# Joining the softmax denominators of four groups into one reciprocal, and placing the tasks of the later turns anew among their units

## The chip, the cores and the metric

The kernel runs on the 8 cores of one Trainium2 chip. Each core works on 4 of the 32 images, and no core waits for another. A time is the device time, in microseconds (us), of the slowest core. A core has TensorE (PE, matrix products and transposes), VectorE (DVE), ScalarE (ACT), GpSimd (POOL) and SyncE (SP), which here only issues DMAs.

## The reference, cut to what matters

```python
x = x + conv3x3(sign(group_norm(x)), sign(w))       # x: (32, 64, 64, 32), a group is one channel
y = group_norm(x)
x1 = windowed_attention(y[..., :16])                # windows of 8 x 8, 4 heads, 64 tokens each
x2 = abs(irfft2(spectral_filter(rfft2(y[..., 16:])))) # amplitude and phase scaled and shifted by channel
x = x + concat(x1, x2) @ proj_w.T + proj_b
# attention: softmax(q k^T / 2 + pos) v, with q, k, v = linear(window)
```

What the change touches is the softmax of the attention: exp(score - max) is multiplied with v and, beside it, with ones, so that the same product gives the sums of the exponentials, the denominators. Each result is later multiplied with the reciprocal of its denominator.

## The kernel before, in words

An image is a chain of stages: load, transpose, sign convolution with residual, statistics, normalisation; then the spectral branch (row transform, column transform, amplitude and phase, inverse transforms) and the attention branch; then the output product and the store. The attention takes an image in 16 *units* (CH = 16) of 16 head-and-window blocks. A unit is: scores on PE (`scores`, L655 adds the position term by a transpose, L658 the products of q and k), row maximum and difference on DVE (`find_max` L1289, `less_max` L1298), exponential on ACT (L895), four transposes on PE (`turn_probs`, L666, into the single bank t_ps), copy on ACT (L901), product with v and ones on PE (`weigh`, L677). The transposes come two units behind, the product three. Four units are a *group* (GRP = 4), so an image has four groups (NGRP). When a group is through, ACT takes its even heads (`even_heads`, L919) and DVE the odd ones (`odd_heads`, L1306) into att_u, group e at unit 4e + 7, which for the last group is unit 3 of the next turn.

Rows 0 to 15 of each 32 partitions of att_u hold values for groups 0 and 1 and denominators for groups 2 and 3; rows 16 to 31 the other way round. A denominator stands alike in all rows of its head block. Before, DVE joins two groups (`add_sums`, one L1313 and one L1314: pair 0 is groups 0 and 2, pair 1 is groups 1 and 3), takes the reciprocals in two halves (`invert_sums`, L1321), swaps the 16-row halves (`divide`, a shuffle L1326) and multiplies both groups (L1331).

The program runs a ramp (image 0 up to its first scores, image 1 up to its normalisation) and then five *turns*: turn(prev, cur, nxt, nx2) has the 16 units of image cur, the output of image prev, the transforms of nxt and the front stages of nx2. I call them turn 0, 1, 2, 3 by cur, and the last one, which has no units of its own, the tail. Each engine has its own table in `turn`: run(place, unit, image, step) puts a step into a unit, at the place *first* (before the unit's own work), *side* (in the middle) or *last* (behind it). at(a, b, c) picks a for turn 0, b for turns 1 and 2, c for turn 3 and the tail. The order on each engine is then fixed, and the engines meet only by semaphores. An instruction that waits holds all behind it on its engine. In the PE table a unit is: first, scores of the next unit, transposes, side, weigh, last.

Three places matter beside the division. The operands q and k are split into three bfloat16 parts and masked by DVE (`blocks`, L1232, part 0 from ACT's copy `first_part`, parts 1 and 2 from POOL's `other_parts`); SP then stores each part to HBM (L441) when it is ready and, behind all three stores, issues ten loads qk_op<-qk_rows (L382, L384, L385) for the scores of the next image; `scores` of that image's unit 0 waits for all of them. `take_spectrum` (L1244 to L1248) frees the second accumulator bank for PE, which `conv(nx2, 1)` (L530, L534) needs. And the tail ends with the last division, `output_att` (L701), `finish` (L1282) and the store (L462).

## Time and profile before

| | |
|---|---|
| median of 3 runs | 252.24 us (249.21 to 254.99) |
| the profiled execution | 249.66 us |
| its span, slowest core (the others 243.0 to 245.7) | 247.9 us |
| PE, DVE, ACT, POOL busy, share of the span | 85%, 78%, 64%, 41% |
| chain that ended last | PE 39%, DVE 22%, ACT 10%, issue 9%, DMA 6% |

The span is that of the first to the last instruction of the slowest core, which the profile shows alone; 1.8 us of the execution's time lie around it. "Busy" is the time in which an engine executes; an engine that waits for a semaphore is idle, and the view names whose signal ended the wait. Stages are cut at the first row maximum (L1289) of each image: 45.01, 94.19, 146.09 and 190.93 us.

### The profile page before, as it was taken

Reading aid. Unit: us, or ns where it says so; the run is one execution under the profiler, and the core shown is the slowest. Engines: PE = TensorE matmul, PEld = TensorE weight load, DVE = VectorE, ACT = ScalarE, POOL = GpSimd, SP = SyncE. Lnnn points to the kernel's source line nnn. Section 1 sums busy time; section 2 is a strip of 40 time slices with the busy share of each in tenths; the row PEclk is TensorE's granted clock in tenths of the full one; section 3 lists DMA queues with packets and bytes.
Section 4 is the critical chain, followed back from the end, with each engine's and each line's share of the span. In section 5 each row is a group of like instructions: output and inputs, shape, how many; then the busy total and the mean of one; then the engine's idle time right before and its main releaser. Section 6 shows DMA issues by size and latency. Waiting matters only on the chain.

```text
span 247.9 us, 5721 instructions; the slowest of 8 cores (243.0 to 247.9 us)
## 1 busy us (share of the span) xinstructions
PE 211.5 (85%) x2187; PEld 157.2 (63%) x2187; DVE 193.7 (78%) x367; ACT 159.5 (64%) x287; POOL 102.1 (41%) x164
## 2 busy tenths in 40 slices
PE   5688798775999799999897999889997888999881
PEld 1424475364857678778565778668776766877651
DVE  1035597799278979999958899999788999977962
ACT  2237633687769568986662799856778796866500
POOL 0000052868808370598081266592763182340000
PEclk9559999799799799999999999999999999999998
DMA  5980168975999430120699431205995000004003
GB/s 93 264 271 0 42 146 229 228 156 136 264 215 211 80 42 3 45 86 4 207 226 212 123 39 45 88 4 178 218 214 158 3 0 1 3 0 89 3 0 85
DMA packets 24763, 27.33 MB, mean 110 GB/s; under 512 B 14048, under 2 KB 19552, under 8 KB 24736
## 3 DMA queue, kind: packets, MB, share of 16 engines
q1 hardware_dynamic: 24128, 26.51, 44.7%
q10 hardware_dynamic: 608, 0.46, 0.8%
q8 instruction: 17, 0.28, 0.5%
q14 instruction: 10, 0.08, 0.1%
HBM read 17.78 MB, written 9.18 MB: 109 GB/s over the span
## 4 chain that ended last, share of the span: by engine, by line
PE 39%; DVE 22%; ACT 10%; issue 9%; DMA 6%; SPq 2%; POOL 1%; DVEq 0%; POOLq 0%; ACTq 0%
PE t_ps L666 6%; PE s_ps L655 6%; DMA qk_op<-qk_rows 5%; DVE smax L1289 5%; PE o_ps L677 3%; PE a_ps L555 3%; PE a_ps L633 3%; DVE prob L1298 3%; PE a_ps L594 3%; ACT probT L901 2%; PE s_ps L658 2%; DVE att_r L1321 2%; DVE qk_blocks L1232 2%; PE a_ps L701 2%; PE a_ps L581 2%
## 5 line engine op out<-in xcount | busy, mean ns | idle before, releaser
L895 ACT ACTIVATE prob<-prob 128x512 f32<-128x512 f32 x64 | 40.4, 631 | 30.1 <-DVE prob L1298 29.7
L666 PE MATMUL t_ps<-c_ident,prob 128*128 128x128 f32 x256 | 40.3, 281 | 10.2 <-ACT probT L901 10.0
L1289 DVE TENSOR_REDUCE smax<-s_ps 128x8 f32<-128x512 f32 x64 | 43.4, 678 | 7.0 <-PE s_ps L658 6.8
L1298 DVE TENSOR_TENSOR prob<-s_ps,smax 128x512 f32<-128x512 f32 x64 | 44.2, 691 | 2.2
L655 PE MATMUL s_ps<-c_ident,c_middle 128*128 128x128 f32 x256 | 41.9, 287 | 3.0 <-DMA qk_op<-qk_rows 2.8
L901 ACT ACTIVATE probT<-t_ps 128x512 f32<-128x512 f32 x64 | 37.7, 590 | 10.0 <-PE t_ps L666 9.5
L655 PEld LDWEIGHTS s_ps<-c_ident,c_middle 128*128 128x128 f32 x256 | 28.7, 146 | 12.4 <-issue 6.8
L666 PEld LDWEIGHTS t_ps<-c_ident,prob 128*128 128x128 f32 x256 | 27.6, 144 | 13.4 <-issue 7.2
L677 PE MATMUL o_ps<-probT,v_op 128*32 128x128 f32 x512 | 27.2, 284 | 0.3 <-ACT probT L901 0.3
L658 PE MATMUL s_ps<-qk_op 96*128 96x128 bf16 x256 | 25.3, 221 | 0.0
L658 PEld LDWEIGHTS s_ps<-qk_op 96*128 96x128 bf16 x256 | 20.2, 99 | 0.8
L1018 POOL TENSOR_TENSOR rstd<-var_eps,minus_half 128x1 f32<-128x1 f32 x4 | 2.2, 554 | 38.8 <-DVE var_eps L1194 33.9
L677 PEld LDWEIGHTS o_ps<-probT,v_op 128*32 128x32 f32 x512 | 10.3, 108 | 10.9 <-issue 8.7
L708 PE MATMUL s_ps<-ones 128*128 128x512 bf16 x49 | 15.1, 449 | 1.0 <-POOL ones L1146 1.0
L895 ACT ACT_TABLE_LOAD x12 | 15.4, 1283 | 0.2
L1099 POOL TENSOR_TENSOR gre<-amp,sc 128x272 f32<-128x272 f32 x4 | 3.0, 761 | 28.3 <-ACT sc L883 28.3
L1321 DVE RECIPROCAL att_r<-sums_of 128x128 f32<-128x128 f32 x16 | 14.0, 914 | 0.1
L1232 DVE TENSOR_SCALAR qk_blocks<-qk_parts,c_first 128x1024 bf16<-128x1024 bf16 (+2 forms) x30 | 13.9, 513 | 0.0
L1161 DVE TENSOR_REDUCE neg_mean<-m_ps 128x1 f32<-128x2 f32 x4 | 0.6, 156 | 14.9 <-PE m_ps L519 14.9
L555 PE MATMUL a_ps<-xn,c_first 128*32 128x256 f32 x128 | 9.3, 440 | 3.2 <-DVE xn L1205 3.2
L1331 DVE TENSOR_TENSOR att<-att_u,sums_of 128x256 f32<-128x256 f32 x16 | 10.5, 695 | 0.3
L633 PE MATMUL a_ps<-c_last,gop 64*128 64x128 f32 x128 | 9.8, 295 | 0.4 <-DVE out_sb L1282 0.4
(152 smaller groups left out, 412.0 us busy)
## 6 DMA issues: line engine op xcount, KB each, us to landing
qk_op<-qk_rows SPq DMA_DIRECT2D x24, 256.0 KB, 9.2
qk_rows<-qk_blocks SPq DMA_DIRECT2D x9, 512.0 KB, 3.1
qk_op<-qk_rows SPq DMA_DIRECT2D x6, 512.0 KB, 7.8
out<-out_sb SPq DMA_DIRECT2D x8, 256.0 KB, 7.4
xin<-x SPq DMA_DIRECT2D x6, 256.0 KB, 8.0
qk_op<-qk_rows SPq DMA_DIRECT2D x8, 192.0 KB, 6.2
qk_rows<-qk_blocks SPq DMA_DIRECT2D x3, 384.0 KB, 5.4
c_last<-in_last SPq DMA_DIRECT2D x1, 913.0 KB, 11.9
```

Of the source, the lines that this page charges most:

```text
L555: last = mm(o[32 * r:32 * r + 32], w[:, g, :], xn[:, r * 2 * T:(r + 1) * 2 * T, :, :].rearrange("p a s w -> p (a s w)"), start=True, stop= ...
L633: last = mm(A[n][:, q * P:(q + 1) * P], gop[rows, q, 1 - part:3 - part, :], inv[rows, part, :], start=part == 0, stop=part == 1)
L655: mm(o[:, r * P:(r + 1) * P], pos_turned, cs["ident"][:, :], is_transpose=True, start=r == 0, stop=False, skip_group_check=True)
L658: last = mm(o[:, r * P:(r + 1) * P], qs, ks, start=False, stop=r == R - 1, skip_group_check=True)
L666: last = nc.tensor.transpose(t_ps[:, r * P:(r + 1) * P], prob[:, u % RING, r * P:(r + 1) * P], cs["ident"][:, :])
L677: last = mm(o_ps[u // GRP % 2][32 * r:32 * r + 32, (u % GRP) * P:(u % GRP + 1) * P], v_op[:, r, u, :], probT[:, u % 2, r * P:(r + 1) * P], ...
L895: a(prob[:, u % RING, :], prob[:, u % RING, :], ACT.Exp).then_inc(sm["prob_ready"], 1)
L901: a(probT[:, u % 2, :], t_ps[:, :], ACT.Copy).then_inc(sm["probT_ready"], 1)
L1232: v_.tensor_scalar(qk_blocks[:, part, first:end, b, :], qk_parts[:, part % 2, columns(n)].rearrange("p (u i) -> p u i", i=TOK), cs["blocks ...
L1289: st.did(v_.tensor_reduce(smax[:, u % 2, :], seg, AX.X, ALU.max))
L1298: v_.tensor_tensor(prob[:, u % RING, :].rearrange("p (a j) -> p a j", j=TOK), seg, smax[:, b, :].unsqueeze(2).to_broadcast([P, 2 * R, TOK] ...
L1321: st.did(v_.reciprocal(att_r[:, cols], sums_of[:, cols]))
```

## The change

`add_sums` now works group by group. Group e goes to the rows of its denominators, even ones or odd ones (a new constant of four columns, sum_rows, takes the place of low_rows and high_rows), so that sums_of holds all four groups' denominators: one L1316 and three L1318 per image. One pair of reciprocals (L1325) inverts them, and the shuffle (L1331) of each of two divisions picks even or odd rows. The partial sums of groups 0 and 1 are made in the image's own turn, those of groups 2 and 3, the reciprocals and both divisions in the next. And the tables of PE, ACT and DVE get other units and places for most steps of turns 1, 2 and 3 (the second and third argument of at); those of turn 0 stay, but for the two partial sums. POOL's and SP's orders are untouched.

```diff
-    out["low_rows"] = (p % 32 < HALF)[:, None]
-    out["high_rows"] = (p % 32 >= HALF)[:, None]
+    low, even = p % 32 < HALF, p % 2 == 0
+    out["sum_rows"] = np.stack([~low & even, ~low & ~even, low & even, low & ~even], 1)
...
-            def add_sums(i, pair):
-
-                dve.wait_ge(sm["au_ready"], NGRP * i + pair + 3)
-                a_, b_ = groups(pair)
-                st.then(v_.tensor_scalar(sums_of[:, :], att_u[:, a_], cs["high_rows"][:, 0:1], None, ALU.mult))
-                st.did(v_.scalar_tensor_tensor(sums_of[:, :], att_u[:, b_], cs["low_rows"][:, 0:1], sums_of[:, :], ALU.mult, ALU.add))
-
-            def invert_sums(i, pair, half):
+            def add_sums(i, e):
+
+                dve.wait_ge(sm["au_ready"], NGRP * i + e + 1)
+                st.settle()
+                group, rows = att_u[:, e * GRP * TOK:(e + 1) * GRP * TOK], cs["sum_rows"][:, e:e + 1]
+                if e == 0:
+                    free(dve, "att_ready", NGRP * i)
+                    st.did(v_.tensor_scalar(sums_of[:, :], group, rows, None, ALU.mult))
+                else:
+                    st.did(v_.scalar_tensor_tensor(sums_of[:, :], group, rows, sums_of[:, :], ALU.mult, ALU.add))
+
+            def invert_sums(i, half):
...
-                st.then(v_.stream_shuffle(sums_of[:, :], att_r[:, :], [(k + HALF) % 32 for k in range(32)]))
+                free(dve, "att_ready", NGRP * i + 2 * pair)
+                st.then(v_.stream_shuffle(sums_of[:, :], att_r[:, :], [(k + HALF) % 32 // 2 * 2 + pair for k in range(32)]))
...
-                run(last, at(6, 7, 7), nx2, lambda: conv(nx2, 0))
-                run(last, at(6, 9, 9), nx2, lambda: conv(nx2, 1))
-                run(side, 8, nxt, lambda: dft_cols(nxt, 0))
-                run(last, 8, nxt, lambda: dft_cols(nxt, 1))
+                run(at(last, last, side), at(6, 7, 8), nx2, lambda: conv(nx2, 0))
+                run(last, at(6, 8, 8), nx2, lambda: conv(nx2, 1))
+                run(side, at(8, 8, 4), nxt, lambda: dft_cols(nxt, 0))
+                run(at(last, side, first), 8, nxt, lambda: dft_cols(nxt, 1))
...
-                run(first, at(1, 0, 0), nxt, lambda: first_part(nxt + 1))
+                run(at(first, side, side), at(1, 0, 0), nxt, lambda: first_part(nxt + 1))
...
-                run(side, 0, cur, lambda: invert(cur, 0))
-                run(last, at(2, 0, 0), cur, lambda: invert(cur, 1))
-                run(side, 0, prev, lambda: add_sums(prev, 0))
-                run(last, 0, prev, lambda: invert_sums(prev, 0, 0))
-                run(last, 0, prev, lambda: invert_sums(prev, 0, 1))
-                run(last, 1, prev, lambda: divide(prev, 0))
-                run(side, 4, prev, lambda: add_sums(prev, 1))
-                run(last, at(5, 5, 7), prev, lambda: divide(prev, 1))
-                run(side, at(5, 5, 6), prev, lambda: invert_sums(prev, 1, 0))
-                run(side, at(5, 5, 7), prev, lambda: invert_sums(prev, 1, 1))
-                run(first, at(3, 3, 3), nxt, lambda: blocks(nxt + 1, 0))
-                run(side, at(3, 6, 6), nxt, lambda: blocks(nxt + 1, 1))
-                run(last, at(3, 6, 6), nxt, lambda: blocks(nxt + 1, 2))
...
-                run(first, at(9, 10, 10), nx2, lambda: residual(nx2, 1))
...
+                run(at(side, last, last), 0, cur, lambda: invert(cur, 0))
+                run(at(last, first, first), at(2, 1, 1), cur, lambda: invert(cur, 1))
+                run(side, at(9, 12, 13), cur, lambda: add_sums(cur, 0))
+                run(side, at(13, 13, 15), cur, lambda: add_sums(cur, 1))
+                run(at(side, side, last), 0, prev, lambda: add_sums(prev, 2))
+                run(side, at(4, 4, 3), prev, lambda: add_sums(prev, 3))
+                run(side, at(4, 5, 5), prev, lambda: invert_sums(prev, 0))
+                run(side, at(5, 6, 5), prev, lambda: invert_sums(prev, 1))
+                run(at(last, side, last), at(5, 6, 5), prev, lambda: divide(prev, 0))
+                run(last, at(6, 6, 7), prev, lambda: divide(prev, 1))
+                run(at(first, first, side), at(3, 2, 2), nxt, lambda: blocks(nxt + 1, 0))
+                run(at(side, side, first), at(3, 2, 4), nxt, lambda: blocks(nxt + 1, 1))
+                run(at(last, last, first), at(3, 6, 4), nxt, lambda: blocks(nxt + 1, 2))
...
+                run(at(side, first, first), at(8, 8, 14), prev, lambda: finish(prev, 1))
...
+                run(at(first, first, side), at(9, 10, 10), nx2, lambda: residual(nx2, 1))
```

How the tables move instructions is seen in the order on the engines. The first place is DVE from unit 0 of turn 1 (den and rec belong to the phase of the spectral branch, att_r and att to the division). Before:

```order
L1261 TENSOR_SCALAR den<-den 128x272
L1264 RECIPROCAL rec<-den 128x136
L1313 TENSOR_SCALAR sums_of<-att_u,c_middle 128x256
L1314 SCALAR_TENSOR_TENSOR sums_of<-att_u,c_middle,sums_of 128x256
L1264 RECIPROCAL rec<-den 128x136
L1321 RECIPROCAL att_r<-sums_of 128x128 x2
L1289 TENSOR_REDUCE smax<-s_ps 128x8
L1298 TENSOR_TENSOR prob<-s_ps,smax 128x512
L1326 STREAM_SHUFFLE sums_of<-att_r 128x256
L1331 TENSOR_TENSOR att<-att_u,sums_of 128x8x32 x2
```

Now, from the same place:

```order
L1318 SCALAR_TENSOR_TENSOR sums_of<-att_u,c_middle,sums_of 128x256
L1261 TENSOR_SCALAR den<-den 128x272
L1264 RECIPROCAL rec<-den 128x136 x2
L1289 TENSOR_REDUCE smax<-s_ps 128x8
L1298 TENSOR_TENSOR prob<-s_ps,smax 128x512
L1232 TENSOR_SCALAR qk_blocks<-qk_parts,c_first 128x16x64 x2
L1289 TENSOR_REDUCE smax<-s_ps 128x8
L1298 TENSOR_TENSOR prob<-s_ps,smax 128x512
L1232 TENSOR_SCALAR qk_blocks<-qk_parts,c_first 128x16x64 x2
```

The first reciprocals and the first division have left units 0 and 1, and the masks of parts 0 and 1 have come into unit 2.

The second place is DVE in unit 6 of turn 1, where the last mask stands. Before:

```order
L1289 TENSOR_REDUCE smax<-s_ps 128x8
L1298 TENSOR_TENSOR prob<-s_ps,smax 128x512
L1232 TENSOR_SCALAR qk_blocks<-qk_parts,c_first 128x16x64 x2
L1168 COPY edge_signs<-signs 32x1122
L1169 COPY edge_signs<-signs 32x1122
L1232 TENSOR_SCALAR qk_blocks<-qk_parts,c_first 128x16x64 x2
```

Now:

```order
L1289 TENSOR_REDUCE smax<-s_ps 128x8
L1298 TENSOR_TENSOR prob<-s_ps,smax 128x512
L1325 RECIPROCAL att_r<-sums_of 128x128
L1331 STREAM_SHUFFLE sums_of<-att_r 128x256
L1336 TENSOR_TENSOR att<-att_u,sums_of 128x8x32 x2
L1161 TENSOR_REDUCE neg_mean<-m_ps 128x1
L1331 STREAM_SHUFFLE sums_of<-att_r 128x256
L1336 TENSOR_TENSOR att<-att_u,sums_of 128x8x32 x2
L1232 TENSOR_SCALAR qk_blocks<-qk_parts,c_first 128x16x64 x2
```

The mask of part 2 now stands behind both divisions; turn 2 has the same order without neg_mean.

The third place is PE in units 8 and 9 of turn 1 (L594 and L599 are the column transforms, L530 and L534 the convolution). Before:

```order
L666 MATMUL t_ps<-c_ident,prob 128x128 x4
L594 MATMUL a_ps<-us,c_middle 128x264 x2
L677 MATMUL o_ps<-probT,v_op 32x128 x4
L594 MATMUL a_ps<-us,c_middle 128x264 x2
L599 MATMUL a_ps<-z,c_middle 128x16 x2
L655 MATMUL s_ps<-c_ident,c_middle 128x128 x4
L658 MATMUL s_ps<-qk_op 128x128 x4
L666 MATMUL t_ps<-c_ident,prob 128x128 x4
L677 MATMUL o_ps<-probT,v_op 32x128 x4
L530 MATMUL a_ps<-signs,conv_w 128x512 x3
L534 MATMUL a_ps<-edge_signs,conv_w 128x512 x3
```

Now:

```order
L666 MATMUL t_ps<-c_ident,prob 128x128 x4
L594 MATMUL a_ps<-us,c_middle 128x264 x4
L599 MATMUL a_ps<-z,c_middle 128x16 x2
L677 MATMUL o_ps<-probT,v_op 32x128 x4
L530 MATMUL a_ps<-signs,conv_w 128x512 x3
L534 MATMUL a_ps<-edge_signs,conv_w 128x512 x3
L655 MATMUL s_ps<-c_ident,c_middle 128x128 x4
L658 MATMUL s_ps<-qk_op 128x128 x4
```

The convolution's second half has moved ahead of the scores of unit 10.

## Rows read from the trace of the kernel before

**Rows 1.** The page of the profiled execution, section 1: busy us of each engine.

```profile
PE 211.5 (85%) x2187; PEld 157.2 (63%) x2187; DVE 193.7 (78%) x367; ACT 159.5 (64%) x287; POOL 102.1 (41%) x164
```

**Rows 2.** Windows by stage: from:to, length, busy us (count) of each engine, PEclk, DMA share, GB/s.

```profile
0.00:45.01 45.01, 33.18 (x201) 18.48 (x201) 22.42 (x57) 19.04 (x38) 8.00 (x18) 0.88 0.60 152
45.01:94.19 49.18, 42.28 (x409) 32.21 (x409) 38.81 (x70) 35.72 (x60) 29.94 (x46) 0.90 0.74 160
94.19:146.09 51.90, 48.34 (x546) 37.75 (x549) 46.35 (x90) 37.14 (x70) 25.72 (x40) 1.00 0.44 109
146.09:190.93 44.84, 40.66 (x482) 32.35 (x475) 40.46 (x75) 34.70 (x63) 26.06 (x40) 1.00 0.52 129
190.93:229.50 38.57, 35.33 (x430) 28.12 (x430) 34.50 (x57) 29.36 (x54) 12.37 (x23) 1.00 0.07 15
229.50:247.90 18.40, 11.71 (x133) 8.31 (x130) 11.20 (x24) 3.60 (x7) 0.00 (x0) 0.96 0.12 29
```

**Rows 3.** Timeline from turn 1's start: start us, us, engine, line, operation.

```profile
94.19 0.68 DVE L1289 TENSOR_REDUCE smax<-s_ps 128x8 f32<-128x512 f32 x1
...
95.52 0.29 DVE L1261 TENSOR_SCALAR den<-den 128x272 f32<-128x272 f32 x1
...
95.84 1.00 DVE L1264 RECIPROCAL rec<-den 128x136 f32<-128x136 f32 x1
...
99.99 0.63 DVE L1289 TENSOR_REDUCE smax<-s_ps 128x8 f32<-128x512 f32 x1
...
101.30 0.60 PE L655 MATMUL s_ps<-c_ident,c_middle 128*128 128x128 f32 x4
```

**Rows 4.** Timeline of TensorE, unit after unit in turn 3.

```profile
217.48 0.66 PE L655 MATMUL s_ps<-c_ident,c_middle 128*128 128x128 f32 x4
...
219.09 0.66 PE L655 MATMUL s_ps<-c_ident,c_middle 128*128 128x128 f32 x4
```

**Rows 5.** Timeline around unit 10 of turn 1; in brackets idle before it, and releaser.

```profile
127.67 0.29 DVE L1244 TENSOR_TENSOR ri<-cos_part,a_ps 128x132 f32<-128x132 f32 x1 [1.12 <-PE a_ps L599]
...
129.01 0.84 PE L530 MATMUL a_ps<-signs,conv_w 128*128 128x512 bf16 x3
...
130.56 0.69 DVE L1174 TENSOR_TENSOR x<-a_ps,x 128x512 f32<-128x512 f32 x1 [1.91 <-PE a_ps L534]
```

**Rows 6.** The chain of waits at the end of turn 2: start us, us, what.

```profile
168.13 0.96 DVE qk_blocks L1232 x2
...
169.11 3.06 DMA qk_rows<-qk_blocks
...
177.56 12.40 DMA qk_op<-qk_rows
```

**Rows 7.** Timeline of TensorE where image 3 begins.

```profile
190.01 0.66 PE L655 MATMUL s_ps<-c_ident,c_middle 128*128 128x128 f32 x4 [1.35 <-DMA qk_op<-qk_rows]
```

**Rows 8.** Windows: the loads of image 3 (columns as in Rows 2).

```profile
170.30:190.00 19.70, 18.00 (x224) 14.23 (x216) 16.32 (x34) 15.19 (x25) 9.94 (x20) 1.00 0.94 233
```

**Rows 9.** Groups of instructions by line: busy us, mean ns, idle before them.

```profile
L1321 DVE RECIPROCAL att_r<-sums_of 128x128 f32<-128x128 f32 x16 | 14.0, 914 | 0.1
...
L1313 DVE TENSOR_SCALAR sums_of<-att_u,c_middle 128x256 f32<-128x256 f32 x8 | 3.9, 483 | 0.0
...
L1314 DVE SCALAR_TENSOR_TENSOR sums_of<-att_u,c_middle,sums_of 128x256 f32<-128x256 f32 x8 | 4.6, 577 | 0.3
```

**Rows 10.** Timeline of VectorE: in the tail, and one pair of multiplies in turn 2.

```profile
164.93 1.95 DVE L1331 TENSOR_TENSOR att<-att_u,sums_of 128x256 f32<-128x256 f32 x2
...
236.72 0.35 DVE L1313 TENSOR_SCALAR sums_of<-att_u,c_middle 128x256 f32<-128x256 f32 x1
...
239.43 0.44 DVE L1326 STREAM_SHUFFLE sums_of<-att_r 128x256 f32<-128x256 f32 x1
...
239.90 0.76 DVE L1331 TENSOR_TENSOR att<-att_u,sums_of 128x256 f32<-128x256 f32 x2
```

**Rows 11.** Instructions of line 1331: duration ns least/median/most, first and last start.

```profile
L1331 DVE TENSOR_TENSOR att<-att_u,sums_of x16: 411/425/1558, 101.7 to 240.2; 128x256 f32<-128x256 f32 x16
```

More of the change, by code:

```diff
@@ L748, in turn @@
                 run(side, 0, prev, lambda: inverse_ky(prev))
[L749 to L753 removed]
+                run(at(first, side, first), at(1, 0, 1), cur, lambda: values(cur, 1))
+                run(at(last, last, first), at(1, 1, 3), nxt, lambda: transpose_z(nxt))
@@ L763, in turn @@
[L763 to L768 removed]
+                    run(side, at(3, 0, 4), prev, lambda: output_rest(prev))
+                    run(at(side, last, last), at(4, 5, 4), prev, lambda: warm(10))
@@ L772, in turn @@
-                run(side, 15, nx2, lambda: project_qk(nx2))
+                run(at(side, last, first), at(15, 14, 10), nxt, lambda: values(nxt, 0))
+                run(at(side, last, last), 15, nx2, lambda: project_qk(nx2))
                 for u in range(CH):
@@ L1393, in turn @@
+                run(side, at(11, 13, 15), nx2, lambda: variance(nx2))
+                run(side, at(13, 15, 15), cur, lambda: take_p(cur, 0))
+                run(at(last, first, side), at(12, 15, 15), nx2, lambda: normalise(nx2))
+                run(last, at(13, 15, 15), cur, lambda: take_p(cur, 1))
                 for u in range(CH):
```

64 lines of the change are left out of this document (27 added, 37 removed).

## The prediction

> **What bounds the kernel now.** I read the page's busy shares first [rows 1]: TensorE (PE) 85%, VectorE (DVE) 78% of 247.9 us, ScalarE 64%, GpSimd (POOL) 41%. No engine is full on average, so I cut the span into its stages [rows 2]: the ramp (45.0 us), the turns of images 0, 1, 2 and 3 (49.2, 51.9, 44.8 and 38.6 us, each from its first row maximum to the next image's), and the tail (18.4 us). The three later turns are two-engine stages: PE is busy 48.3 of 51.9, 40.7 of 44.8, 35.3 of 38.6 us, DVE 46.4, 40.5 and 34.5. Taking work from DVE alone is worth at most what PE leaves.
>
> The waits inside the turns say where they alternate. In the first unit of a turn DVE is the limit: its row maximum of unit 1 stands 5.8 us behind that of unit 0 [rows 3], filled with reciprocals, although a unit of PE's own work alone repeats every 1.61 us [rows 4]. Near unit 10 of turn 1 it is the other way: DVE waits 1.12 us for the column transform and 1.91 us for the convolution [rows 5]. At the end of turn 2 neither decides: the chain goes from the mask of the second part of q and k (168.13) over its store to the ten loads, the last of which lands 12.4 us after it was issued [rows 6], and TensorE's first score of image 3 waits 1.35 us for it at 190.01 [rows 7]. In these 19.7 us the DMA engines are 94% busy at 233 GB/s [rows 8], so that end moves only with the time at which the loads may start.
>
> **Fewer denominators.** Per image two reciprocals (0.914) and one tensor_scalar (0.483) go, and one scalar_tensor_tensor (0.577) comes [rows 9]; shuffles and multiplies stay two and four. 2 x 0.914 + 0.483 - 0.577 = **1.73 us** less of DVE per image, 6.9 us in all. Where it counts differs by turn.
>
> **Turn 0.** The placement stays; two partial sums of image 0 (0.483 + 0.577) come in at units 9 and 13. DVE is busy 38.8 of 49.2 us there [rows 2], so most lies in idle time: bounds 0 and +1.1, I take **+0.2**.
>
> **Turn 1.** Units 0 to 6 shed 2 tensor_scalars and 2 reciprocals (2.8 us), and the edges (0.9) move into unit 7, but not all of it is got. Unit 1 now holds the second half of the phase reciprocal, unit 2 both first masks. DVE would ask for the scores of unit 2 about 5.5 us into the turn: 1.33 (94.19 to 95.52), 0.58, 0.32 and 1.00 in unit 0, 1.00 and 1.33 in unit 1 [rows 3]. PE starts them at 101.30, 7.1 us in [rows 3], because the projection, the inverse transform and the values stand ahead, all still there. They are out a microsecond later, at 8.1. The mask of part 0 fills 0.9 of the gap, once ScalarE has made that part, and 1.6 us are new idle; ScalarE now does unit 0's exponential ahead of that copy, 0.6 us later. The next units wait for PE and ScalarE about another microsecond, the odd heads of unit 3 for their even ones among it.
>
> Units 8 to 10: convolution half 1 moves from the end of PE's unit 9 to the end of unit 8, right behind the column transforms, and its bank is freed only by DVE's taking of the spectrum. So DVE waits for the transform as before, and PE then holds the scores of unit 10 behind a convolution of 1.4 us (twice three matmuls as at 129.01): 0.5 and 2.4 us of idle by my count, against 1.12 and 1.91. The residual of that half goes behind the row maximum of unit 10. After it DVE is the limit to the turn's end, with 1.06 us of partial sums more than before. In sum the idle time stays about the 4.6 us that it was, and the turn gives what the work gives: **-1.7**. Bounds: 0, if the new idle eats the gain; -3.0, if the turn comes down to PE's 48.3 plus half a microsecond.
>
> **Turn 2.** The third mask decides, since the loads are issued behind it. Before, parts 1 and 2 were masked together in unit 6: the last load's landing was 20.9 us after part 1 was ready (169.11 to 190.0). Now parts 0 and 1 are masked in unit 2, so their stores are long done, but part 2 stands at the end of unit 6 behind the second reciprocal and both divisions. I put unit 6 at 17.0 us into the turn (it was at 20.7, 1.33 ahead of the mask at 168.13): the scores of unit 2 at 8.1 as in turn 1, then 1.33 + 0.87 for unit 2 with a mask, 2.7 for unit 3 with its heads and the wait for them, 1.33 + 0.42 for unit 4 with a partial sum, 1.33 + 0.9 for unit 5 with a reciprocal. It lasts 1.33 + 0.9 + 1.7 + 1.3 + 0.87 = 6.1 (row maximum, reciprocal, a division and a half-disturbed one, see below, and a mask), so part 2 is ready at 23.1. From there come a store of 0.5 MB, 3.07 MB of loads and 0.5 MB of output, 4.1 MB at the 233 GB/s above: 17.6 us, and about 2 us of start: landing at 42.8, against 43.9 (190.01 - 146.09) now. PE is busy 40.7 in this turn, the engines would be through in about 41, so this wait ends last: **-1.1**, and about 2 us of work saved elsewhere in this turn turns into a longer wait for qk_op. Bounds: -3 (multiplies undisturbed, unit 6 early) and +4 (rival 2).
>
> **Turn 3.** Its first 15 us are DVE's, its second half PE's; there are no further loads. Work saved: 1.73 plus a DVE that enters the turn caught up, less what PE does not leave: 35.3 of 38.6 is busy, and from unit 8 on PE's rows follow one another. **-1.1**, bounds 0 and -2.8.
>
> **Tail.** Here the joined division costs. Behind the last heads stood tensor_scalar, scalar_tensor_tensor, two reciprocals, a shuffle and two multiplies; now one scalar_tensor_tensor, two reciprocals, and twice shuffle and multiplies. The tensor_scalar took 0.35 and a gap of 0.03, a shuffle 0.44 and 0.03, the multiplies 0.76 and 0.04 with an idle POOL [rows 10]: 0.47 + 0.80 - 0.38 = **+0.9**, all on the path. PE's order in the tail is the one it was; the table's entries for it name other slots with the same sequence. Bounds +0.7, +1.4.
>
> **Sum:** 0.2 - 1.7 - 1.1 - 1.1 + 0.9 = -2.8 us, on the profiled execution's 249.66: 246.9. The median of the runs shown, 252.24, stands 2.6 above that execution and their lowest 0.45 below it. I take 0.6 of this spread for a median of a few runs: **247.5 us**.
>
> **Where a rule and a row meet.** The multiplies att take 425 ns in the median and up to 1558 [rows 11]; a pair takes 0.76 us in the tail, where POOL is idle, and 1.95 at 164.93, where it works [rows 10]. My 1.7 and 1.3 for the two pairs of unit 6 lie between. The Trainium skill, "SBUF — State Buffer", section "Who interferes with whom", says that a VectorE instruction with two SBUF inputs contends with a GpSimd instruction that reads SBUF, and that the later one fully blocks. By that rule the four multiplies would cost 4 x 0.43 where POOL sits waiting for the sines; the trace agrees at its two ends.
>
> **The rivals.**
> 1. *The turns close up* (chance 0.32). The table empties the crowded units 0 and 5 and fills 2, 10 and 13; if the divisions of unit 6 fall into POOL's wait for the sines, each pair costs 0.76 instead of 1.5, part 2 is ready 1.5 us sooner, and the idle of DVE falls too: turn 1 -3.0, turn 2 -2.6, turn 3 -2.5, tail and turn 0 +1.1, together -7.0: 242.7. For it: DVE idles only where it waits for PE (4.6 us in turn 1), and PE for DVE, which a better mixture can mend. Against it: the idle my walk finds at units 2, 3 and 10, and the landing in turn 2.
> 2. *The third mask comes late* (chance 0.07). If unit 6 begins where it did (20.7) and both divisions meet POOL's phase work, 1.33 + 0.9 + 2 x (0.47 + 1.95) + 0.87 = 7.9 puts part 2 at 28.6 and the landing at 48.3: turn 2 grows by 4.4, and with the tail's 0.9 the kernel is 5.3 slower: 255.0. Turn 2 loses from the point where part 2 is ready later than 24.3 us into turn 2. Against it: 2.8 us of work have left the units before.
> 3. *The saving is off the path* (0.15): the turns follow PE and the loads, +0.2, -0.5, -0.5, -0.4, +0.9: 249.4 by the profiled execution, up to 251 by the median. Nothing suggests that the change does not do what it says: two reciprocals per image are gone from the order.
>
> **How the numbers follow.** The forecast has 0.46. A measurement of this kernel tells about 2% (5 us) from no change. Faster by more: rival 1 nearly whole, and little of the forecast: 0.34. Slower: rival 2, 0.07. Within: 0.59. The range goes from just under rival 1 to rival 3 with the median's offset: 242.5 to 252; outside lie rival 2 and the far end of rival 1.
>
> **What would show it.** In the changed kernel: eight reciprocals att_r of 0.91 us instead of sixteen; turn 1 near 50.2, turn 2 near 43.7, turn 3 near 37.5 us, the tail 19.3; a wait of TensorE for qk_op at the start of image 3 that is longer than 1.35 us (about 3), with the last mask near 23 us into turn 2; a DVE wait near unit 2 for scores, and one near unit 10. It would be wrong if that wait for qk_op were gone (then the engines bound turn 2), if turn 1 ended under 49.5 us, or if part 2 were masked later than 24.3.

## The result, and the profile after

The changed kernel takes **250.93 us** (median of 15 runs, 249.75 to 257.02) against 249.21 us for the kernel before on the same chips (15 runs, 247.88 to 254.99): a ratio of 1.007, 95% interval 1.0038 to 1.0102. The forecast was 247.5 us. The time lies inside the range, and within 2%, but it moved the other way: slightly up instead of down. The 252.24 us shown ahead of the prediction are the median of three of the fifteen runs of the kernel before. (Ratios compare undisturbed runs only, so they can differ a little from the quotient of the medians.)

The profiled execution took 250.8 us, its slowest core, core 5, 249.0. The page's busy shares of that core answer [rows 1]:

```profile
PE 213.0 (86%) x2187; PEld 160.6 (65%) x2187; DVE 189.2 (76%) x359; ACT 159.6 (64%) x287; POOL 102.9 (41%) x164
```

VectorE's work fell from 193.7 to 189.2 us, by 4.5 instead of the 6.9 that the prediction counted for the fewer denominators. The windows by stage answer [rows 2]: turns 0, 1, 2 and 3 of core 5, the last one to its last row maximum, and turn 3 of core 2.

```profile
44.09:92.67 48.58, 41.94 (x409) 31.92 (x409) 39.24 (x72) 35.41 (x60) 30.30 (x46) 0.89 0.75 163
92.67:144.56 51.89, 47.78 (x550) 37.85 (x553) 46.59 (x87) 37.50 (x70) 26.08 (x40) 1.00 0.45 111
144.56:189.15 44.59, 42.25 (x503) 34.25 (x496) 40.54 (x73) 35.48 (x64) 26.20 (x40) 1.00 0.50 128
189.15:227.38 38.23, 35.28 (x369) 28.19 (x366) 29.96 (x53) 27.08 (x49) 12.30 (x23) 0.87 0.01 2
...
187.57:222.02 34.45, 30.67 (x369) 24.19 (x365) 29.65 (x52) 26.72 (x49) 12.40 (x23) 1.00 0.01 2
```

Three things stand here. VectorE is as busy in turns 1 and 2 (46.6 and 40.5 us) as before (46.4 and 40.5), and the turns are as long (51.9 and 44.6). Turn 3 takes 34.45 us on a core whose clock holds, 37.05 before, but 38.23 on core 5, where the granted clock falls. And the tail, measured from the last row maximum to the end, is 21.6 us on every core; it was 19.9. ([rows 2] cut the tail 1.52 us behind the last row maximum: its 38.57 and 18.40 us are 37.05 and 19.92 by this cut.)

**VectorE, first mask pairs of turn 1** (start, duration, engine, line, operation; in brackets the idle time before it), core 5, with GpSimd's subtractions beside them:

```profile
98.10 3.64 DVE L1232 TENSOR_SCALAR qk_blocks<-qk_parts,c_first 128x1024 bf16<-128x1024 bf16 x2 [0.25 <-ACT qk_parts L836]
...
102.98 2.24 DVE L1232 TENSOR_SCALAR qk_blocks<-qk_parts,c_first 128x1024 bf16<-128x1024 bf16 x2
...
115.54 0.88 DVE L1232 TENSOR_SCALAR qk_blocks<-qk_parts,c_first 128x1024 bf16<-128x1024 bf16 x2
```

```profile
98.15 2.13 POOL L1025 TENSOR_TENSOR qkf<-qkf,qk_parts 128x1024 f32<-128x1024 f32 x1 [0.66 <-ACT qk_parts L836]
...
101.89 2.14 POOL L1030 TENSOR_TENSOR qk_parts<-qkf,qk_parts 128x1024 bf16<-128x1024 f32 x1 [0.43 <-DVE qk_blocks L1232]
```

The same pair takes 0.88 us in unit 6 and 3.64 and 2.24 in unit 2: there it stands beside a subtraction of GpSimd that starts with it or is under way. All masks together went from 13.9 to 21.3 us, on the page's groups of costly instructions:

```profile
L1232 DVE TENSOR_SCALAR qk_blocks<-qk_parts,c_first 128x1024 bf16<-128x1024 bf16 (+2 forms) x30 | 13.9, 513 | 0.0
```

```profile
L1232 DVE TENSOR_SCALAR qk_blocks<-qk_parts,c_first 128x1024 bf16<-128x1024 bf16 (+2 forms) x30 | 21.3, 757 | 0.3 <-ACT qk_parts L836 0.3
```

(the first fence is before, the second after). The division went the other way, as rival 1 had it: in unit 6 both pairs of multiplies find GpSimd waiting, and the group falls from 10.5 to 6.1 us.

```profile
113.48 0.76 DVE L1336 TENSOR_TENSOR att<-att_u,sums_of 128x256 f32<-128x256 f32 x2
...
114.86 0.76 DVE L1336 TENSOR_TENSOR att<-att_u,sums_of 128x256 f32<-128x256 f32 x2
```

**TensorE, start of turn 3**, core 5, answers [rows 7]; and ScalarE in the same stretch:

```profile
188.51 0.66 PE L655 MATMUL s_ps<-c_ident,c_middle 128*128 128x128 f32 x4
...
191.11 0.72 PE L666 MATMUL t_ps<-c_ident,prob 128*128 128x128 f32 x4 [1.72 <-ACT probT L901]
```

```profile
187.41 1.28 ACT L895 ACT_TABLE_LOAD   x1
188.70 0.63 ACT L895 ACTIVATE prob<-prob 128x512 f32<-128x512 f32 x1
189.24 1.11 ACT L911 ACTIVATE v_op<-m_ps 64x128 f32<-64x128 f32 x4
190.37 0.60 ACT L901 ACTIVATE probT<-t_ps 128x512 f32<-128x512 f32 x1
```

The scores of image 3 start with no wait for the loads, on any core: [rows 7]'s 1.35 us are gone. (Before, cores 0, 2, 4 and 7 waited for them, 0.45 to 1.65 us, and the four others did not.) Instead TensorE waits 1.72 us for ScalarE's copy, which stands behind a table load, an exponential and four copies of the values (L911). From the next windows one reads what follows on core 5 (busy times as in [rows 2], then the granted clock), and, behind the dots, on core 2, which had the same wait:

```profile
190.00:194.00 4.00, 2.89 (x16) 2.92 (x17) 3.93 (x7) 2.43 (x6) 0.76 (x1) 0.69 0.00 0
194.00:198.00 4.00, 4.00 (x25) 3.50 (x25) 0.29 (x1) 2.77 (x4) 0.61 (x1) 0.50 0.02 4
...
193.00:197.00 4.00, 2.94 (x35) 2.41 (x34) 2.75 (x4) 3.96 (x6) 2.63 (x4) 1.00 0.00 0
```

In the second window of core 5 the clock is at 0.50, the 1.2 GHz level, with TensorE 100% busy and VectorE nearly idle; it stays there from 191.5 to 201.8 us; a wait of 4.66 us of VectorE for scores stands at 198.95. Three of the eight cores (0, 1 and 5) fell so; their turn 3 took 37.3, 36.6 and 38.2 us, the other five 34.4 to 34.5.

**The tail**, VectorE on core 2, answers [rows 10]:

```profile
226.28 0.47 DVE L1318 SCALAR_TENSOR_TENSOR sums_of<-att_u,c_middle,sums_of 128x256 f32<-128x256 f32 x1
231.05 0.48 DVE L1306 SCALAR_TENSOR_TENSOR att_u<-o_ps,c_middle,att_even 128x256 f32<-128x256 f32 x1 [4.29 <-ACT att_even L919]
...
232.09 1.76 DVE L1325 RECIPROCAL att_r<-sums_of 128x128 f32<-128x128 f32 x2
...
235.73 0.76 DVE L1336 TENSOR_TENSOR att<-att_u,sums_of 128x256 f32<-128x256 f32 x2
```

VectorE idles 4.29 us and then does the whole division of the image in one chain, while TensorE waits for it. Before, the first half of the division filled that time, and the wait for the even heads was 0.97 us:

```profile
232.19 1.76 DVE L1321 RECIPROCAL att_r<-sums_of 128x128 f32<-128x128 f32 x2
...
234.47 0.76 DVE L1331 TENSOR_TENSOR att<-att_u,sums_of 128x256 f32<-128x256 f32 x2
236.20 0.48 DVE L1306 SCALAR_TENSOR_TENSOR att_u<-o_ps,c_middle,att_even 128x256 f32<-128x256 f32 x1 [0.97 <-ACT att_even L919]
```

### The profile page after: what moved, and what is told of

The parts are those of the page before. It is cut to its first block, busy times and chain, and to the rows that moved or that the text cites. A ratio compares the mean times of both kernels' runs of the same rounds, so it can differ in the third digit from the quotient of the medians.

```text
span 249.0 us, 5736 instructions; the slowest of 8 cores (243.2 to 249.0 us)
## 1 busy us (share of the span) xinstructions
PE 213.0 (86%) x2187; PEld 160.6 (65%) x2187; DVE 189.2 (76%) x359; ACT 159.6 (64%) x287; POOL 102.9 (41%) x164
## 4 chain that ended last, share of the span: by engine, by line
PE 49%; DVE 18%; ACT 11%; issue 9%; POOL 1%; ACTq 1%; DMA 1%; DVEq 0%; POOLq 0%
PE s_ps L655 8%; PE t_ps L666 8%; PE o_ps L677 5%; DVE qk_blocks L1232 4%; PE a_ps L633 3%; PE s_ps L658 3%; DVE smax L1289 3%; PE a_ps L594 3%; ACT probT L901 3%; PE a_ps L555 3%; PE a_ps L642 3%; PE a_ps L701 2%; PE m_ps L612 2%; DVE prob L1298 2%; ACT v_op L911 1%
## 5 line engine op out<-in xcount | busy, mean ns | idle before, releaser
L901 ACT ACTIVATE probT<-t_ps 128x512 f32<-128x512 f32 x64 | 37.9, 593 | 16.7 <-PE t_ps L666 16.4
L666 PE MATMUL t_ps<-c_ident,prob 128*128 128x128 f32 x256 | 40.3, 281 | 9.4 <-ACT probT L901 9.3
L655 PE MATMUL s_ps<-c_ident,c_middle 128*128 128x128 f32 x256 | 43.3, 294 | 2.5 <-DMA qk_op<-qk_rows 1.7
L655 PEld LDWEIGHTS s_ps<-c_ident,c_middle 128*128 128x128 f32 x256 | 29.8, 150 | 12.8 <-issue 7.3
L677 PE MATMUL o_ps<-probT,v_op 128*32 128x128 f32 x512 | 27.9, 291 | 0.3 <-ACT probT L901 0.3
L1232 DVE TENSOR_SCALAR qk_blocks<-qk_parts,c_first 128x1024 bf16<-128x1024 bf16 (+2 forms) x30 | 21.3, 757 | 0.3 <-ACT qk_parts L836 0.3
L1306 DVE SCALAR_TENSOR_TENSOR att_u<-o_ps,c_middle,att_even 128x256 f32<-128x256 f32 x16 | 7.7, 481 | 8.0 <-ACT att_even L919 7.9
L633 PEld LDWEIGHTS a_ps<-c_last,gop 64*128 64x128 f32 x128 | 8.6, 204 | 1.6 <-issue 1.6
```

The costliest lines, as they stand in the source:

```text
L633: last = mm(A[n][:, q * P:(q + 1) * P], gop[rows, q, 1 - part:3 - part, :], inv[rows, part, :], start=part == 0, stop=part == 1)
L655: mm(o[:, r * P:(r + 1) * P], pos_turned, cs["ident"][:, :], is_transpose=True, start=r == 0, stop=False, skip_group_check=True)
L666: last = nc.tensor.transpose(t_ps[:, r * P:(r + 1) * P], prob[:, u % RING, r * P:(r + 1) * P], cs["ident"][:, :])
L677: last = mm(o_ps[u // GRP % 2][32 * r:32 * r + 32, (u % GRP) * P:(u % GRP + 1) * P], v_op[:, r, u, :], probT[:, u % 2, r * P:(r + 1) * P], ...
L901: a(probT[:, u % 2, :], t_ps[:, :], ACT.Copy).then_inc(sm["probT_ready"], 1)
L1232: v_.tensor_scalar(qk_blocks[:, part, first:end, b, :], qk_parts[:, part % 2, columns(n)].rearrange("p (u i) -> p u i", i=TOK), cs["blocks ...
```

## The experiments

Each kernel ran on one chip beside runs of the kernel before; a time is the median, and a ratio is to the kernel before. The stages are read core by core in one profiled execution of each kernel; "held" means a core whose granted clock was 1.00 in the stage.

**e1_masks_back**: the three masks at their old places in turns 1 and 2.

```diff
-run(at(first, first, side), at(3, 2, 2), nxt, lambda: blocks(nxt + 1, 0))
-run(at(side, side, first), at(3, 2, 4), nxt, lambda: blocks(nxt + 1, 1))
-run(at(last, last, first), at(3, 6, 4), nxt, lambda: blocks(nxt + 1, 2))
+run(first, at(3, 3, 3), ...blocks 0); run(side, at(3, 6, 6), ...blocks 1); run(last, at(3, 6, 6), ...blocks 2)
```

> The changed kernel with the three masks of q and k back in unit 3 (first) and unit 6 (side, last) for turns 1 and 2; all else as changed. Theory M (the masks of unit 2 run beside GpSimd's work on the parts and take 3.6 and 2.2 us instead of 0.87 each): both pairs return to about 0.9 us, VectorE's busy time falls by about 8 us in all, and turn 1 shrinks from 51.9 to 49.5 or 50, turn 2 by 0 to 1.5 (its loads may then end last). Rival P (TensorE's and ScalarE's own rows set units 0 to 6, the long masks lie in idle time): the masks are short again, but turns 1 and 2 stay within 0.5 us of 51.9 and 44.6.

Measured: 252.18 us, ratio 1.0072 (1.0027 to 1.0117). The masks cost 14.3 us again, so the collision was undone, and turn 1 on the one core that held (core 5) reads

```profile
92.18:143.78 51.60, 47.62 (x551) 37.83 (x554) 43.32 (x88) 37.59 (x70) 26.00 (x40) 1.00 0.45 112
```

3.3 us less work for VectorE, 0.3 us less time. The seven other cores took 53.1 us with a mean clock of 0.94 between 110 and 140 us (0.94 in the kernel before as well, on its six cores of 53.0 to 53.2). Turn 2 took 44.8 us. At the start of turn 3 TensorE has the wait of 1.73 us on four cores, and these four fell to half clock behind it (37.3 to 37.9 us); on the four others, whose loads came later, the idle time is split in two, and none of them fell (34.5 us). The collision is real, but it alone is not what keeps turn 1 long: rival P's half microsecond holds.

**e2_values_behind**: in unit 15 of turns 1 and 2 ScalarE copies the next image's first values behind its own work instead of in front of it.

```diff
-run(side, 15, nxt, lambda: take_values(nxt, 0))
+run(at(side, last, last), 15, nxt, lambda: take_values(nxt, 0))
```

> The changed kernel, only ScalarE's copy of the next image's values goes behind the copy of the transposed probabilities in unit 15 of turns 1 and 2. Theory C (TensorE's clock is granted at half for 6 to 8 us from the start of turn 3 on three of eight cores, behind a wait of 1.72 us for that copy, and those cores are the slowest): the wait falls to about 0.6 us, no core shows a granted clock near 0.5 between 190 and 204 us, turn 3 is 34.4 us on all cores, and the slowest core gains 2 to 3 us. Rival: the lower clock comes at that place whatever the wait, with the same frequency, and the time stays within 1 us.

Measured: 247.5 us, ratio 0.9937 (0.99 to 0.9973): a little faster than the kernel before, and its interval lies wholly below that of the changed kernel. Turn 3 takes 33.3 us on all eight cores, and none falls to half clock; TensorE's wait there is 0.57 us. The other stages stay as they were.

**e3_join_only**: the joined division in the tables of before (partial sums in units 12, 13, 0 and 4, reciprocals and divisions in units 4 and 5). **e4_place_only**: the new tables with the old division at its old places.

> The kernel before with the joined denominators alone: its tables stay, only the steps of the division stand as the joined form asks (partial sums at units 12 and 13, 0 and 4, reciprocals and divisions in units 4 and 5). If the saving of 1.73 us per image is on the path: turns 1 to 3 shorter by 1 to 1.7 us each, tail 0.9 to 1.0 longer, in all 2 to 4 us faster than before. If it is off the path: turns within 0.5 us, and the tail makes it 0.5 to 1 slower.

> The changed tables with the old division in pairs (its steps where they stood before). If the placement carries the loss: masks in unit 2 are long (2 to 3.6 us) as in the changed kernel, turns 1 and 2 are 1.5 us longer than the changed kernel's, and the whole is slower than the changed kernel by 2 to 5 us. If the placement carries the gain of turn 3 (34.4 against 37.3), that turn stays under 36 us on undisturbed cores here too.

Measured: e3 253.79 us, ratio 1.0175 (1.0065 to 1.0285); e4 256.14 us, ratio 1.0216 (1.013 to 1.0302). In e3, turns 1 and 3 of core 2 read

```profile
91.83:144.12 52.29, 48.02 (x542) 37.56 (x545) 43.60 (x88) 36.86 (x70) 25.63 (x39) 1.00 0.42 108
...
189.04:230.40 41.36, 37.71 (x402) 30.46 (x402) 30.07 (x54) 28.61 (x51) 12.80 (x24) 0.88 0.07 14
```

The join alone takes 2.8 us of work off VectorE in turn 1 and gives nothing back (52.3 against 51.9 us); turn 3 is 38.7 us even on its two cores that held (37.05 before), 40.2 to 40.3 on five with a mean clock of 0.96, and 41.4 on core 2, at 0.50 from 192.5 to 202.8 us, behind a wait of TensorE of 1.30 us; its tail is 20.8, which is the 0.9 us of the chain. Why turn 3 grew on the cores that held stays open. The placement alone makes turn 1 55.0 us on a core that held and up to 56.5 on the others, and turn 2 48.4 (there at a clock of 0.93 to 0.96); its turn 3 is 35.6 us on the five cores that held. By the stages each part alone is longer than both together (e3 by about 4 us; its interval overlaps that of the changed kernel), so neither explains the result by itself. And the worth of the join depends on the tables: +0.4 us of turn 1 and +1.6 of turn 3 in the old ones, -3.1 and -1.1 in the new ones (51.9 against 55.0, 34.45 against 35.6).

**e5_thin_masks**: e2 with the masks of parts 0 and 1 on 64 of 1024 columns in turns 1 and 2.

> On top of e2: in turns 1 and 2 the masks of parts 0 and 1 (those of unit 2) write one sixteenth of their columns and leave the rest, so they cost next to nothing; the loads and all waits stay. Theory M (the long masks are on the path): turn 1 falls from 51.9 to under 50.5 us and turn 2 from 44.6 to under 43.5. Rival P (TensorE's own rows set the turn): both stay within 0.5 us.

Measured: 244.23 us, ratio 0.9795 (0.9706 to 0.9883, two runs). Turns 1 and 2 are 51.1 and 43.8 us. But the masks did not get cheap:

```profile
95.21 2.36 DVE L1235 TENSOR_SCALAR qk_blocks<-qk_parts,c_first 128x64 bf16<-128x64 bf16 x2 [0.25 <-ACT qk_parts L836]
...
99.10 2.40 DVE L1235 TENSOR_SCALAR qk_blocks<-qk_parts,c_first 128x64 bf16<-128x64 bf16 x2
```

A pair with a sixteenth of the columns still takes 2.36 us. Taken apart, the first instruction of the first pair took 2.21 us and the second 0.23: GpSimd's subtraction ran from 95.26 for 2.13 us, and the first mask ended with it. VectorE's work fell by 0.9 us only, so this run tests the collision and not the question it was made for; e11 puts that right.

**e6_tail_split**: e2, and for the last image alone groups 0 and 2 are inverted and divided in the tail's idle time, into a tile of their own; groups 1 and 3 follow as before. The partial sum of group 1 goes behind `take_p` in unit 15. (The diff is shortened: the whole edit also adds a small constant, 1e-30, to the first partial sum.)

```diff
+if prev == B - 1:
+    run(last, 0, prev, lambda: invert_sums(prev, 0), lambda: invert_sums(prev, 1), lambda: divide(prev, 0))
```

> On top of e2: the last image's division is split again, groups 0 and 2 in the tail's idle time, groups 1 and 3 at its end, and the partial sum of group 1 goes behind the taking of the inverse transform. If the tail's 1.7 us are 1.0 for the joined division and 0.8 for what stands ahead of it: the tail falls from 21.6 to about 20 us (1.25 less at the division, 0.4 less ahead), the whole by 1.5 us, about 1.3% under the kernel before. Rival (the tail follows TensorE's chain of transposes): within 0.3 us of 21.6.

Measured: 245.9 us, ratio 0.9862 (0.98 to 0.9923). The tail is 20.2 to 20.3 us on all cores, 1.4 less than e2's, and the first division stands where VectorE idled. All of it is won in the division: the last odd heads come 9.0 us behind the last row maximum in e2 and e6 alike, so the 0.4 us expected ahead of it did not come.

```profile
224.77 1.76 DVE L1326 RECIPROCAL att_r<-sums_of 128x128 f32<-128x128 f32 x2
...
228.58 0.48 DVE L1307 SCALAR_TENSOR_TENSOR att_u<-o_ps,c_middle,att_even 128x256 f32<-128x256 f32 x1 [0.75 <-ACT att_even L920]
```

**e7_sines_later**: e2 with ScalarE's sines (and their table loads) in unit 8 of turns 1 and 2, as before, instead of unit 7.

```diff
-run(first, at(8, 7, 8), cur, lambda: sines(cur))
+run(first, 8, cur, lambda: sines(cur))
```

> On top of e2: ScalarE's sines go back to unit 8 in turns 1 and 2, so that the even heads of unit 7 no longer wait for two table loads' worth of work. If that wait (0.94 us of VectorE) costs turn 1: 0.5 to 1 us less in turn 1. If TensorE sets the pace, turn 1 stays at 51.9, and the inverse transform may come later and cost up to 1 us.

Measured: 246.49 us in a single run, so only the stages are compared (e9, with five runs, has the same ones). Turn 1 takes 50.8 us on held cores, 1.1 less; turn 2 does not move. In the changed kernel the sines stand ahead of the even heads, and VectorE waits for those:

```profile
118.69 0.48 DVE L1306 SCALAR_TENSOR_TENSOR att_u<-o_ps,c_middle,att_even 128x256 f32<-128x256 f32 x1 [0.94 <-ACT att_even L919]
```

**e8_fill_wait**: the changed kernel, with six matmuls of ones into a free bank in TensorE's 1.72 us wait at the start of turn 3. They compute nothing that is used.

> The changed kernel with six matmuls of ones in TensorE's wait of 1.72 us at the start of turn 3; nothing else is moved, the wait itself stays. Theory C (the engine's idleness makes the clock fall): no core falls to half clock between 190 and 204 us, turn 3 is 34.4 to 34.8 us on all cores, the kernel 1 to 2 us faster than the changed one. Rival (the clock falls there for another reason, or the order of e2 helped for another): two to five of eight cores still fall.

Measured: 248.63 us, ratio 0.9966 (0.9925 to 1.0007). Turn 3 is 34.4 to 34.5 us on all eight cores. On core 5, where the changed kernel had 0.50:

```profile
190.04 1.47 PE L749 MATMUL a_ps<-ones 128*128 128x512 bf16 x6
...
191.87 0.63 PE L666 MATMUL t_ps<-c_ident,prob 128*128 128x128 f32 x4 [0.35 <-ACT probT L909]
```

```profile
194.00:198.00 4.00, 3.89 (x47) 3.06 (x45) 2.46 (x5) 3.68 (x5) 2.13 (x3) 1.00 0.02 4
```

Nothing on the path became shorter; only the idle time was filled, and the clock held. So the fall at this place needs the idle time. The idle time alone does not decide it: five of the eight cores of the changed kernel had the same wait and held, and TensorE waited 1.65 us for the loads on core 7 of the kernel before and 2.06 us on core 1 of e12 with a clock of 1.00.

**e9_together**: e2, e6 and e7 in one kernel.

> The changed kernel with three edits at once: ScalarE's first values of the next image behind its other work in unit 15 (as in e2), the last image's division split again so that groups 0 and 2 are divided in the tail's idle time (as in e6), ScalarE's sines in unit 8 as before (as in e7). If the gains lie in different places they add up: turn 1 50.8 us, turn 2 44.6, turn 3 33.3, tail 20.3 on a core whose clock holds; that is 1.1 us below e6's 245.9, so about 244.8 and a ratio of about 0.982 to the kernel before. If the tail's split and the later sines meet on VectorE (in the tail there are no sines, so there is no place for it), it would stay at e6's 245.9.

Measured: **244.43 us** (5 runs, 244.04 to 245.36), ratio 0.9847 (0.982 to 0.9875). Turns 1 to 3 are 50.8, 44.6 and 33.3 us on held cores, and the tail is 20.2 to 20.4 on all: the three gains add up.

**e10_less_pe**: e2 with the position term left out in the odd units of images 1 and 2.

```diff
+bare = i in (1, 2) and u % 2 == 1
-for r in range(R):
+for r in range(0 if bare else R):
```

> e2 with 64 TensorE instructions less in turns 1 and 2 together: the scores of images 1 and 2 leave the position term out in their odd units (8 units x 4 transposes per image at about 0.16 us each, 5.1 us of TensorE's work per turn; the output is then not the reference's). It is the mirror of e5, which took VectorE's masks away and got 0.8 us a turn. Theory P (TensorE sets the pace of turns 1 and 2 once the division is joined): turn 1 falls from 51.9 and turn 2 from 44.6 by most of 5.1, say 3 to 5 us each, whole kernel about 240. Theory D (VectorE sets it): under 1 us each, about 246. Theory B (both engines wait for each other in turn, so that only work taken from both helps): 1 to 2.5 us each, about 243 to 245.

Measured: 246.56 us, ratio 0.9906 (0.9871 to 0.9941). Turn 1 is 51.3 us on seven cores (-0.6), turn 2 43.5 to 43.9 (-0.7 to -1.1). The transposes were smaller than I had priced them: TensorE's work fell by 3.2 us in turn 1 (47.8 to 44.6), not by 5.1. A fifth of it reached the time of turn 1, and none of it in the first eight units, whose row maxima stand where they stood. TensorE does not set the pace alone. Here the loads are in sight: five cores wait for qk_op at the end of turn 2, and on core 7, with the longest wait, the clock was 0.50 from 187.4 to 190.8 us, and its turn 3 took 35.5 us instead of 33.3 to 33.7.

```profile
186.08 0.66 PE L656 MATMUL s_ps<-c_ident,c_middle 128*128 128x128 f32 x4 [1.84 <-DMA qk_op<-qk_rows]
```

**e11_one_column**: e2 with the masks of parts 0 and 1 on one column in turns 1 and 2. **e12_one_column_less_pe**: e11 and e10 together.

```diff
+if n >= 3 and part < 2:
+    end, cols, wide = first + 1, slice(first * TOK, first * TOK + 1), 1
```

> e2, with the masks of parts 0 and 1 in turns 1 and 2 on a single column instead of 1024 (the output is then not the reference's). In e5 masks of 64 columns still took 1.2 us each behind GpSimd's subtract of 2.13 us, so that e5 left the collision in place and took only 0.9 us off VectorE in turn 1. If the wait for GpSimd belongs to the width or form of the transfer, a one-column mask escapes it: the two pairs, now 5.9 us in turn 1 and about 5.0 in turn 2, cost 0.3. Theory D (VectorE sets the turns): turn 1 falls by 3 to 5 us, to 47 to 49, turn 2 by 2.5 to 4, whole kernel about 240. Theory B (engines wait for each other in turn: masks moved back in e1 took 3.3 us of work off VectorE and 0.3 off the turn): turn 1 51.0 or 0.9 less than 51.9, turn 2 43.8, whole about 245.5, and VectorE idles at unit 3 for scores instead. If even one column waits for GpSimd, the pairs stay near 2.2 us and the time that of e5 (244.2).

> e11 and e10 together: one-column masks, and no position term in the odd units of images 1 and 2 (output not the reference's). Alone, e10 took 0.6 us off turn 1 and 0.7 off turn 2 for 3.2 us less of TensorE's work. Theory B (the engines alternate as limit): work taken from both gives more than the two alone, 3 to 5 us in turn 1, whole kernel about 240. Theory C (in turns 1 and 2 a third thing holds: ScalarE's chain of exponential and copy, and the loads of q and k in turn 2): the sum of the two or less, turn 1 about 50.5, turn 2 not under 43.5, whole about 244.

Measured: e11 244.03 us, ratio 0.9783 (0.975 to 0.9815); e12 244.5 us, ratio 0.9807 (0.9779 to 0.9834). In e11 the collision is gone, and the row maximum of unit 2 waits for scores instead:

```profile
95.39 0.34 DVE L1235 TENSOR_SCALAR qk_blocks<-qk_parts,c_first 128x1 bf16<-128x1 bf16 x2 [0.25 <-ACT qk_parts L836]
97.94 0.69 DVE L1292 TENSOR_REDUCE smax<-s_ps 128x8 f32<-128x512 f32 x1 [2.21 <-PE s_ps L658]
```

Turn 1 of e11 (core 2), and then that of e12 (core 3):

```profile
89.96:140.47 50.51, 47.60 (x551) 37.81 (x553) 41.85 (x87) 37.50 (x70) 25.75 (x40) 1.00 0.45 114
```

```profile
90.21:140.13 49.92, 44.41 (x518) 34.23 (x521) 41.59 (x87) 37.27 (x70) 26.05 (x40) 1.00 0.45 115
```

4.7 us less for VectorE gave 1.4 us of turn 1 (51.9 to 50.5); 3.2 us less for TensorE on top gave another 0.6. The two add up in turn 1, as theory C of e12 had it (its figures were too high: 50.5 us for turn 1, measured 49.9, and not under 43.5 for turn 2, measured 42.9), and theory B's "more than the two alone" fell; theory D of e11 (3 to 5 us) fell as well. The kernel as a whole did not gain: e12 and e11 are not told apart. In turn 2 the two gave 1.5 and 1.7 us, and there the loads decide in e12: TensorE waits 0.5 to 2.1 us for qk_op on all eight cores, with the last load landing 40.8 to 42.4 us into the turn. Core 1 has the longest wait:

```profile
184.19 0.66 PE L656 MATMUL s_ps<-c_ident,c_middle 128*128 128x128 f32 x4 [2.06 <-DMA qk_op<-qk_rows]
```

## Why the prediction was wrong, step by step

Against the sum, on core 2 of both kernels, whose clock held from turn 1 to turn 3 (stages cut at row maxima, the tail at the last one):

| | forecast | measured | by |
|---|---|---|---|
| turn 1 | -1.7 | 0.0 | the windows, 51.9 and 51.9 |
| turn 2 | -1.1 | -0.2 | 44.8 and 44.6 |
| turn 3 | -1.1 | -2.6 | 37.05 and 34.45 |
| tail | +0.9 | +1.7 | 19.9 and 21.6 |
| together | -3.0 | -1.1 | |
| half clock in turn 3, slowest core | none | +3.8 | 38.23 and 34.45 |

The time lies inside the stated range partly by luck: the range was set around 249.66 and 252.24 us, while the kernel before has a median of 249.21, and a gain in turn 3 larger than forecast was undone by a fall of the clock that was not forecast at all. Core 2 of the kernel before is also one of only two with the shorter turn 1; the six others took 53.0 to 53.2 us there.

**Turn 0 (+0.2).** Not told apart. The mean over eight cores is 47.9 us before and 48.8 after, but kernels with the same turn 0 as the changed one have means of 47.7 to 49.0, and e4, without the added sums, 47.4. The term lies between 0 and about 1.

**Turn 1 (-1.7): "the turn gives what the work gives" failed.** It failed twice. First, the work did not fall: VectorE was busy 46.6 us, not 44.6. I priced the masks at 0.87 a pair, from a row where GpSimd did something else, though I had put the pair right behind ScalarE's first copy, the very signal that also starts GpSimd's subtraction. The pairs of unit 2 took 3.64 and 2.24: +4.1 us in turn 1. The Trainium skill, "SBUF — State Buffer", section "Who interferes with whom", says that `tensor_scalar` can enter a mode that takes the port pair shared with GpSimd, and that the later of two such instructions fully blocks. I had used that section for the multiplies only. The trace agrees that they block: in e5 the mask of 64 columns that met a subtraction of 2.13 us took 2.21 and its neighbour 0.23. In the order it does not: the mask's row begins 0.04 us ahead of the subtraction (98.10 and 98.15 above), and yet the mask is the one that waits; here the measurement decides. A mask of one column was not held up even with the subtraction under way (0.34 a pair). Second, where the work did fall, the turn did not follow: -3.3 us of work gave -0.3 (e1), -2.8 gave +0.4 (e3), -4.7 gave -1.4 (e11). The idle time that I had held constant at 4.6 us is what moved: by the windows VectorE idled 5.6 us of turn 1 before, 5.3 in the changed kernel and 8.7 in e11. The sines ahead of the even heads, a step of ScalarE that I had not costed, took a further 1.1 us (e7).

**What holds turn 1.** The row maxima of the units, in us from the turn's start on core 3:

```
unit        0    1    2     3     6     7     8     9     10    15    next
after       0.0  3.8  9.0  12.5  18.1  23.7  29.2  31.9  37.8  48.3  51.9
e5          0.0  3.8  8.0  11.6  17.4  23.0  28.3  31.0  37.0  47.4  51.1
e11         0.0  3.8  8.0  10.5  17.3  22.9  27.8  30.5  36.4  46.9  50.5
e12         0.0  3.8  7.5   9.6  16.9  22.5  27.5  30.1  36.1  46.3  49.9
```

With short masks unit 2 stands at 8.0 in e5 and e11 alike: TensorE has no scores sooner, and the 8.1 of the prediction's walk was right. At unit 3 e11 is 2.0 us ahead and e12 2.9; at unit 6 only 0.8 and 1.2, and e5, with 3.9 us more work for VectorE in the turn than e11, is there only 0.1 us behind it. What was taken from VectorE became waits: in e11 on core 3 it waits 2.21 us for the scores of unit 2, 0.83 for those of unit 3, 0.68 for the even heads of unit 3 and 0.29 for the scores of unit 5. Unit 6 (two divisions, a reciprocal, a mask: 5.6 us of VectorE in all three) and unit 9 (about 6 us in all three, where VectorE waits for the column transform and the convolution) do not change, because their work or their waits are their own. There are only two buffers for scores, so an engine cannot run more than two units ahead, and time won in one place is kept only where the next crowded unit was the limit anyway. That this buffer depth is the reason is argued from the rows; no run had a third buffer.

**Turn 2 (-1.1): the landing did not decide.** The third mask's time was right: part 2 was ready 23.0 us into the turn (23.1 in the text). But the forecast wait of about 3 us for qk_op did not come, on any core. The last load landed 41.1 to 42.2 us into the turn, not at 42.8, and TensorE came to the scores that need it only at 42.4. So "the engines would be through in about 41" failed: PE is busy 42.25 us in that window, not 40.7. Before, eight products with v (`values`, L612, 1.0 us at 191.17) and the second unit's scores fell just outside the window (x482 against x503 instructions), so that the stage cut had understated TensorE. The prediction's own condition, "then the engines bound turn 2", is what happened. The landing is close behind, 0.2 us on two cores. And the wait of 1.35 us that I took as the end of turn 2 was that of the slowest core; on the four cores of the kernel before that did not wait, turn 2 took 44.2 us, so against them the changed turn is 0.4 longer.

**Turn 3 (-1.1): mis-sized, and an event missed.** The gain at held clock is 2.6 us, near my outer bound of 2.8, and 3.7 with e2. The tables alone give 1.5 of it (e4, 35.6 us) and the join on top of them 1.1; which step of the tables does it stays open. What I missed is that a longer wait of TensorE behind ScalarE's table load and value copies can bring the clock down: 1.72 us idle on every core, half clock on three. e2 shortens the wait and e8 fills it; in both no core falls. From the changed kernel's 250.93 us to e8's 248.63 lie 2.3 us. That is the fall's price for the slowest of eight cores. It is enough to explain why the change came out above the kernel before: without the fall (e8, ratio 0.9966, 0.9925 to 1.0007) it is not told from it.

**Tail (+0.9).** The term for the division was right: last odd heads to last multiply took 4.46 us before (236.20 to 240.66) and takes 5.44 (231.05 to 236.49), +0.98, and e3's tail shows +0.9. Missed was what the tables do just ahead of it: both halves of the row inverse of the spectral branch now stand in unit 14, the even heads come late (a wait of 0.72 us), a partial sum stands ahead of ps_sb, and the last heads (ScalarE's even ones) come 8.5 us behind the last row maximum instead of 7.7: +0.8. e4, with the new tables and the old division, has that part alone: 20.9 to 21.1 us, 1.0 to 1.2 above the kernel before. "PE's order in the tail is the one it was" is where I stopped looking.

**The rivals.** Rival 1's price was right (0.76 a pair in unit 6), its conclusion was not: the turns did not close up. Rival 3 (saving off the path, 249.4 to 251) came nearest in time, and e1, e3 and e11 show its mechanism for turn 1. It does not hold for the join in the new tables (e4 against the changed kernel), nor for turn 3, which gained more than it said. Rival 2 did not occur.

## What to carry to other kernels

Price an instruction from a row that has the same neighbours on the other engines: if one signal releases your instruction and another engine's, they will run side by side. Before counting saved work as saved time, find the crowded steps of the stage and ask whether the saving lies in front of one. On TensorE's path a wait costs more than its length when the clock falls behind it; look for table loads and copies in front of the copy that TensorE waits for. Read a stage on all cores before calling one wait its end, and ask what the cut between stages leaves outside. And for a joined step at the end of a kernel, where an engine idles anyway, split it again: that alone gave 1.4 us here.
